# Row maxima 64 steps ahead of the scores instead of 52, and the first stack placed over two DMA queues

## What was changed

LEAD goes from 52 to 64, one whole head. The value products are not touched. In the setup, the stack of head 0 is placed by two queues (queries by sync, keys by GpSimd); the rows of ones of `k_st` move from the sync queue to GpSimd's; the parts of each batch are stored by four DMAs instead of twelve, those of batch 1 inside the loop, after the maxima rows of unit 1; and VectorE computes statistics and variances one group earlier.

```diff
--- before.py
+++ after.py
@@ -32,7 +32,7 @@
 UQ = SEQ // 2
 UNITS = 2 * NHEADS
 STEPS = UNIT * UNITS
-LEAD = 52
+LEAD = 64
 LAG = 3
 PROBS = 3
 PAIR_STEPS = 4 * UNIT
@@ -51,7 +51,7 @@
 VC = DK + 1
 ROUTE_STEPS = 24
 STACK_SEM = 16 * 2 * 2
-DIRECT_SEM = 16 * 2 * 3
+DIRECT_SEM = 16 * 3
 MROW_SEM = 16 * MROWS * 4
 
 
@@ -77,15 +77,13 @@
         sp.dma_start(dst[rows, buf, :].bitcast(F32), src).then_inc(landed[h % STACKS], 16)
 
 
-def place_stack(sp, part, q_st, k_st, h, landed):
+def place_stack(queue, part, w, dst, h, landed):
 
     b, heads = h // HEADS, slice(DK * (h % HEADS), DK * (h % HEADS) + DK)
-    for n, (i, j) in enumerate(PRODUCTS):
+    for n, ij in enumerate(PRODUCTS):
         rows, buf = stack_rows(h, DK * n, DK)
-        sp.dma_start(q_st[rows, buf, :].bitcast(F32), part[0][i][heads, b, :].bitcast(F32)
-                     ).then_inc(landed[h % STACKS], 16)
-        sp.dma_start(k_st[rows, buf, :].bitcast(F32), part[1][j][heads, b, :].bitcast(F32)
-                     ).then_inc(landed[h % STACKS], 16)
+        queue.dma_start(dst[rows, buf, :].bitcast(F32), part[w][ij[w]][heads, b, :].bitcast(F32)
+                        ).then_inc(landed[h % len(landed)], 16)
 
 
 def setup_programs(nc, ctx, io, parts_d, keep, stacks, vh, bank):
@@ -137,7 +135,7 @@
                          "iota_done", "const_out")]
     b_cols, ball_done = sem("b_cols"), sem("ball_done")
     parts_written = [sem(f"parts_written{b}") for b in range(BATCH)]
-    ones_landed = sem("ones_landed")
+    ones_landed, key_placed = sem("ones_landed"), sem("key_placed")
 
     x_t = x.rearrange("b (n p) d -> p (b n) d", p=P)
 
@@ -148,29 +146,19 @@
         for g in range(GROUPS):
             sp.dma_start(xs[:, 4 * g:4 * g + 4, :], x_t[:, 4 * g:4 * g + 4, :]).then_inc(x_landed[g], 16)
 
-        sp.wait_ge(one_set, 1)
-        for h in range(STACKS):
-            for i in range(MROWS):
-                rows, buf = stack_rows(h, ROWS + i, 1)
-                sp.dma_start(k_st[rows, buf, :].bitcast(F32).rearrange("a (c s) -> a c s", s=P), one_rows[:]
-                             ).then_inc(ones_landed, 16)
-        for b in range(BATCH):
-            heads = slice(HEADS * b, HEADS * b + HEADS)
-            for first, groups in ((0, 2), (2, 1), (3, 1)):
-                done = 4 * b + first + groups
-                cols = slice(512 * first, 512 * (first + groups))
-                if b == 0 and first == 3:
-                    sp.wait_ge(ql_done, done)
-                    sp.wait_ge(kl_done, done)
-                    place_stack(sp, part, q_st, k_st, 0, stack_landed)
-                for i, (sq, sk) in enumerate(((qh_done, kh_done), (ql_done, kl_done))):
-                    for w, part_done in ((0, sq), (1, sk)):
-                        sp.wait_ge(part_done, done)
-                        sp.dma_start(parts_d[w, heads, i, :, cols], part[w][i][:, b, cols].bitcast(F32)
-                                     ).then_inc(parts_written[b], 16)
-            if b == 0:
-                sp.wait_ge(parts_written[0], 16 * 4 * 3)
-                load_stack(sp, parts_d, q_st, k_st, 1, stack_landed)
+        sp.wait_ge(ql_done, GROUPS // 2)
+        place_stack(sp, part, 0, q_st, 0, stack_landed)
+        store_parts(sp, 0)
+        sp.wait_ge(parts_written[0], 16 * 4)
+        load_stack(sp, parts_d, q_st, k_st, 1, stack_landed)
+
+    def store_parts(sp, b):
+
+        heads = slice(HEADS * b, HEADS * b + HEADS)
+        for w, part_done in ((0, ql_done), (1, kl_done)):
+            sp.wait_ge(part_done, GROUPS // 2 * (b + 1))
+            for i in range(2):
+                sp.dma_start(parts_d[w, heads, i], part[w][i][:, b, :].bitcast(F32)).then_inc(parts_written[b], 16)
 
     def setup_gpsimd(pool):
         nc.gpsimd.memset(one_rows[:], 1.0).then_inc(one_set, 1)
@@ -218,6 +206,14 @@
 
         for g in range(GROUPS):
             rsqrt(g)
+        pool.wait_ge(kl_done, GROUPS // 2)
+        place_stack(pool, part, 1, k_st, 0, [key_placed])
+        pool.wait_ge(one_set, 1)
+        for h in range(STACKS):
+            for i in range(MROWS):
+                rows, buf = stack_rows(h, ROWS + i, 1)
+                pool.dma_start(k_st[rows, buf, :].bitcast(F32).rearrange("a (c s) -> a c s", s=P), one_rows[:]
+                               ).then_inc(ones_landed, 16)
         constants()
 
     def setup_scalar(act):
@@ -324,13 +320,13 @@
                                     ps_v[g % 2][:].rearrange("p (k h v) -> p k h v", k=4, v=DK),
                                     bias.to_broadcast([P, 4, HEADS, DK]), ALU.add).then_inc(v_done, 1)
 
-        for i in range(-3, GROUPS + 1):
-            in_groups(shifts, i + 2)
-            in_groups(statistics, i + 3)
+        for i in range(-4, GROUPS + 1):
             in_groups(query_low, i - 1)
-            in_groups(moments, i + 3)
+            in_groups(statistics, i + 4)
+            in_groups(moments, i + 4)
+            in_groups(variances, i + 4)
             in_groups(key_low, i - 1)
-            in_groups(variances, i + 3)
+            in_groups(shifts, i + 3)
             if i - 1 == 0:
                 dve.wait_ge(sums_done, 2)
                 dve.wait_ge(vh_one, 1)
@@ -400,8 +396,8 @@
         nc.tensor.transpose(ps_v[1][:, 2 * FT:2 * FT + EXPERTS], b2_sb[:], ident[0:EXPERTS, 0:EXPERTS]
                             ).then_inc(b_cols, 1)
 
-    done = dict(xt=xt_done, q=ql_done, k=kl_done, v=v_done, b_all=ball_done, parts=parts_written, ones=ones_landed)
-    return (setup_sync, setup_gpsimd, setup_scalar, setup_vector, setup_tensor), turn_biases, done
+    done = dict(xt=xt_done, q=ql_done, k=kl_done, v=v_done, b_all=ball_done, parts=parts_written, ones=ones_landed, key=key_placed)
+    return (setup_sync, setup_gpsimd, setup_scalar, setup_vector, setup_tensor), (turn_biases, store_parts), done
 
 
 def main_stage(nc, ctx, io, weights, out, scratch, keep, stacks):
@@ -429,7 +425,7 @@
     blank = sb("blank", [P, 4 * XW])
 
     with ExitStack() as first:
-        programs, turn_biases, done = setup_programs(nc, first, io, parts_d, keep, stacks, vh, bank)
+        programs, (turn_biases, store_parts), done = setup_programs(nc, first, io, parts_d, keep, stacks, vh, bank)
     setup_sync, setup_gpsimd, setup_scalar, setup_vector, setup_tensor = programs
 
     probs = sb("probs", [P, PROBS, 4, 512])
@@ -533,6 +529,8 @@
     def _(sp):
         def load_head(h):
 
+            if h == HEADS:
+                sp.wait_ge(done["parts"][1], 16 * 4)
             if h >= STACKS:
                 sp.wait_ge(score_ps, 2 * UNIT * (h - STACKS + 1))
             load_stack(sp, parts_d, q_st, k_st, h, stack_landed)
@@ -592,8 +590,8 @@
         sp.dma_start(b_d.rearrange("e p w -> p e w"), b_all[:]).then_inc(b_stored, 16)
         for u in range(UNITS):
             load_m_rows(u)
-            if u == 0:
-                sp.wait_ge(done["parts"][1], 16 * 4 * 3)
+            if u == 1:
+                store_parts(sp, 1)
             if u % 2 == 0 and u // 2 + 2 < NHEADS:
                 load_head(u // 2 + 2)
             if u % 4 == 1:
@@ -641,6 +639,7 @@
                 direct = DIRECT_SEM - STACK_SEM if h % STACKS == 0 else 0
                 pe.wait_ge(stack_landed[h % STACKS], STACK_SEM * (h // STACKS + 1) + direct)
             if s == 0:
+                pe.wait_ge(done["key"], DIRECT_SEM)
                 pe.wait_ge(done["xt"], GROUPS)
             if s == 2:
                 pe.wait_ge(done["v"], GROUPS)
```

## The computation

```python
xn = layernorm(x) * gamma + beta
q = (xn @ Wq + bq)...; k = (xn @ Wk + bk)...; v = (xn @ Wv + bv)...      # 8 heads
scores = einsum('bhsd,bhtd->bhst', q, k) / sqrt(dk)
p = softmax(scores, axis=-1)
att = einsum('bhst,bhtd->bhsd', p, v)
x = x + att.reshape(S, B, D, H).sum(axis=-1).reshape(B, S, D)
xf = layernorm(x)
# gate: top 2 of 8 experts, softmax of their logits
h = xf @ W0[e] + b0[e];  g = silu(xf @ W1[e] + b1[e]);  y = (h * g) @ W2[e] + b2[e]
x = x + sum over the two experts of gate * y
```

## The kernel as it stood

| | |
|---|---|
| time, median of 3 runs | 1157.71 us (1147.5 to 1160.19) |
| profiled execution, its own time | 1155.17 us |
| its span in the trace | 1152.5 us |
| TensorE (PE) busy | 1020.9 us (89%) |
| VectorE (DVE) busy | 925.5 us (80%) |
| ScalarE (ACT) busy | 720.8 us (63%) |
| chain that ended last: PE / DVE / ACT / sync queue (SPq) | 62% / 17% / 8% / 4% of the span |
| granted clock of TensorE, mean | 0.947 |

### Its profile

One profiled execution on the slowest core, in us unless ns is written; L12 is line 12 of the kernel. 1 busy time (PEld: TensorE's weight loads), 2 busy tenths in 40 slices (PEclk: granted clock), 3 DMA queues, 4 the chain that ended last, 5 costly groups with the idle time before them and its releaser, 6 DMA issues.

```text
span 1152.5 us, 21135 instructions
## 1 busy us (share of the span) xinstructions
PE 1020.9 (89%) x7511; PEld 573.2 (50%) x7511; DVE 925.5 (80%) x2098; ACT 720.8 (63%) x1367; POOL 293.6 (25%) x340
## 2 busy tenths in 40 slices
PE   5688999899989989999999999999998889999990
PEld 3434444444444444444444444444444667777770
DVE  5685988989798898989987898997861887778873
ACT  5404776667567667767765776775677656666650
POOL 2101111241232124133111411200120364444442
PEclk9856999999899999999998999998999999999995
DMA  5652411241222124223122412200213478666646
GB/s 145 146 172 66 129 61 38 104 112 54 106 69 81 38 104 112 60 110 88 52 56 86 112 53 79 65 3 2 78 41 126 147 219 291 218 217 213 211 132 234
DMA packets 68774, 127.65 MB, mean 111 GB/s; under 512 B 16438, under 2 KB 40958, under 8 KB 64062
## 3 DMA queue, kind: packets, MB, share of 16 engines
q1 hardware_dynamic: 56750, 95.84, 27.8%
q0 software_dynamic: 10368, 29.24, 7.4%
q10 hardware_dynamic: 1552, 1.23, 0.3%
HBM read 72.30 MB, written 52.86 MB: 109 GB/s over the span
## 4 chain that ended last, share of the span: by engine, by line
PE 62%; DVE 17%; ACT 8%; issue 6%; SPq 4%; DMA 2%; POOL 1%; ACTq 1%; POOLq 0%; DVEq 0%
PE bank L683 19%; PE bank L669 18%; DVE blockmax L919 8%; PE bank L651 8%; ACT probs L827 6%; PE bank L728 5%; PE bank L729 4%; PE bank L730 4%; SPq L169 2%; DVE hid_l L1164 1%; DVE hid L1157 1%; PE bank L700 1%; ACT xs L241 1%; DMA x_in<-y_scratch 1%; PE bank L741 1%
## 5 line engine op out<-in xcount | busy, mean ns | idle before, releaser
L919 DVE TENSOR_REDUCE blockmax<-bank 128x1 f32<-128x512 f32 x1024 | 645.8, 681 | 106.1 <-PE bank L651 104.7
L827 ACT ACTIVATE probs<-bank 128x512 f32<-128x512 f32 x1024 | 537.3, 604 | 285.3 <-PE bank L669 285.1
L651 PE MATMUL bank<-k_st,q_st 48*128 48x512 f32 x1024 | 419.3, 473 | 31.7 <-DVE blockmax L919 22.6
L669 PE MATMUL bank<-q_st,k_st 50*128 50x512 f32 x1024 | 395.8, 453 | 38.1 <-ACT probs L827 29.9
L669 PEld LDWEIGHTS bank<-q_st,k_st 50*128 50x128 f32 x1024 | 179.1, 190 | 222.7 <-ACT probs L827 172.6
L683 PE MATMUL bank<-probs,vh 128*17 128x256 f32 x4096 | 279.4, 392 | 0.7 <-ACT probs L827 0.7
L651 PEld LDWEIGHTS bank<-k_st,q_st 48*128 48x128 f32 x1024 | 184.8, 195 | 96.7 <-DVE blockmax L919 82.3
L683 PEld LDWEIGHTS bank<-probs,vh 128*17 128x17 f32 x4096 | 95.6, 98 | 124.2 <-ACT probs L827 41.6
L1306 POOL DMA_INDIRECT y_scratch<-y_row,to_row x92 | 99.1, 1078 | 116.7 <-DVE y_row L1198 94.1
L865 ACT ACTIVATE hid<-bank,b_sb 128x512 f32<-128x512 f32 x92 | 63.3, 688 | 55.0 <-PE bank L730 31.7
L1296 POOL DMA_INDIRECT sorted_scratch<-x_row,slot_i x64 | 62.5, 976 | 134.4 <-DVE slot_i L1048 117.4
(11 more groups left out here) (175 smaller groups left out, 740.1 us busy)
## 6 DMA issues: line engine op xcount, KB each, us to landing
w_sb<-w_scratch SPq DMA_DIRECT2D x23, 1024.0 KB, 6.6
sorted_scratch<-blank SPq DMA_DIRECT2D x8, 2112.0 KB, 7.2
w_scratch<-w_hl POOLq DMA_DIRECT2D x24, 512.0 KB, 3.0
w_sb<-w_scratch SPq DMA_DIRECT2D x23, 512.0 KB, 3.7
w_raw<-in_L_ffn_W_dram POOLq DMA_DIRECT2D x24, 256.0 KB, 5.0
x_sb<-sorted_scratch SPq DMA_DIRECT2D x23, 264.0 KB, 3.6
q_st<-m_parts SPq DMA_DIRECT2D x256, 1.0 KB
q_st<-parts_scratch SPq DMA_DIRECT2D x15, 256.0 KB
```

The costliest lines, as they stand in the source:

```text
L651: nc.tensor.matmul(ps_m[s % 3][:], q_st[rows, buf, q:q + P], k_st[rows, buf, 512 * j:512 * j + 512], start=True, stop=True, tile_position= ...
L669: nc.tensor.matmul(ps_s[s % 3][:], k_st[rows, buf, P * t:P * t + P], q_st[rows, buf, q:q + 512], start=True, stop=True, tile_position=(HAL ...
L827: nc.scalar.activation(probs[:, g % PROBS, j, :], ps_s[s % 3][:], ACT.Exp).then_inc(probs_done, 1)
L919: vec.tensor_reduce(blockmax[:, u % 2, c, j:j + 1], ps_m[s % 3][:], AX.X, ALU.max).then_inc(max_done, 1)
```

## Measured

Faster: a run takes 3.3% less time than it did.

The kernel after takes 1113.59 us (median of 4 runs, 1109.96 to 1126.38) against 1154.38 us for the kernel before on the same chip: a ratio of 0.967, 95% interval 0.957 to 0.977. That is about 41 us less, where 1135 us (1121 to 1148) was forecast.

The account below looks back on a forecast made before the run. Two stretches were taken to matter: the start, to the first score matmul at 90.77 us, and the loop of some 797 us. Savings of 15 + 3 + 1 + 4 = 23 us gave 1135 us, range 1121 to 1148.

Parts of the forecast that it names:

- the serial matmuls: First twelve steps of each head: maxima and scores on one half; four steps 3.05 us, not 2.73; removal saves about 15 us.
- the loop's term of the sum: Loop of 1024 steps: 15 us from ending same-half matmuls in 16 heads, plus an estimated 3 us in head 0.
- The forecast for head 0: First steps of head 0, where at half clock a serial pair costs more: an estimated 3 us added to the gain.
- The rival: Loop: overlapped matmuls make TensorE lose full clock longer; 100 us more costs 32 us, giving 1167 us; slower 0.04.
- The start: Up to the first score: about 1 us net from maxima and their rows, 4 us from the setup.
- the end of the setup set the first max matmul: Setup: variance one group earlier leaves the 4.46 us cycle; estimated 0.5 us off each of eight groups, 4 us.
- the first score would not wait for its maxima rows any more: Start: later batch 1 stores remove the 8.15 us wait; twelve more maxima cost 7.3 us; net about 1 us less.

## Review

### Why the prediction was wrong: the lead moved more than the serial matmuls

The main cause of the outcome is the lead of 64 in the loop. With that one constant changed and nothing else, the kernel took 1117.06 us, a ratio of 0.969; with all of the change but the lead it took 1155.67 us, a ratio of 1.004 (0.999 to 1.009). The whole change gives 1113.59, and the 3.5 us between that and the lead alone lie within the spread of its runs. The direction was forecast rightly; the amount, 23 us, was about half of what came.

The step that failed is the loop's term of the sum. It priced a lead of 64 as the end of the serial matmuls, 15 us, with an estimated 3 us more in head 0, and put nothing for the step at which the maxima are then written, for the even heads or for the clock. In the profiled executions the lead alone took 40 us off the loop (796.3 to 756.2 us), and the whole change 29.6.

In what follows a group is four steps, and each microsecond that TensorE spends at half clock is priced at 0.345 us, an estimate from groups that took 4.17 us at a granted clock of 0.50 and 2.73 at 1.00.

- **Serial matmuls, forecast 0.32 us in three groups in each head, 15 us: right.** The forecast took them from the first twelve steps of a head, where scores and maxima use the same half of the array's rows. At full clock, and in a kernel in which GpSimd's split of the expert weights was kept away from VectorE's write of the maxima, odd heads take 45.2 us at a lead of 52; they take 44.2 at 64: 1.0 us, or 14.5 us in heads 1 to 15. With a lead of 76 the same price turned up at the other end of the head, groups of 3.07 and 3.05 us beside 2.74. The Trainium skill, "TensorE: Matmul & The Clock Gate", section "Part 3: Packing small matmuls — row/col tiling", says that matmuls on different row tiles run concurrently in one array; the trace agrees, with a score and a max matmul that both start at 515.65 us. The forecast for head 0, 3 us on top of its 1 us, was near: it took 50.6 us before, 48.1 after the change and 45.7 with the lead alone; the half clock in it is counted with the clock below.

- **A term that the sum did not have: the write of the maxima and GpSimd's split of the weights, 7 us at equal clock.** A lead sets not only which head the maxima are on; it also sets at which step of a unit of 32 their result is written. At 52 that was step 14, where GpSimd is often splitting weights, and a write of 0.17 us took up to 1.29 us; the group behind it grew by the same amount (4.14 us for 3.01). At 64 it is step 2, and all 32 writes take 0.17 to 0.18 us. Putting the split onto the write at a lead of 64 brought back 27.7 us: the writes grew by 13.1 us and the groups behind them by 16.0, and more time at half clock is priced at 13. But taking the split off the write at a lead of 52 left the time where it was (ratio 0.9998): it gave its 7 us in the groups, while the clock in those runs was 0.942 instead of 0.951 and took about as much.

- **A second missing term, in even heads, 0.4 to 1 us each or 3 to 7 us in all, read from the traces and not isolated by a run.** There the work of a finished pair shares VectorE with the row maxima. With the lead at 64, the group at step 16 falls from 3.41 (already without the meeting of write and split) to 2.77 us and that at step 48 from 3.79 to 3.16, while the one at step 36 rises from 3.19 to 3.82 at full clock, and to about 5.0 where the clock falls (from exponential to exponential). Even heads at full clock and without the meeting go from 52.2 to 52.8 us down to 50.8, of which the serial matmuls are 1.0.

- **The clock, which the forecast had only as its rival: it did not turn against the change.** The rival was that overlapped matmuls lose the full clock for longer. The granted clock of the loop was 0.97 before and 0.96 after, and with the lead alone 0.98. With the lead alone the runs had 97 us at half clock, with before 120; by 0.345 us for each that is 8 of its 37 us. So 14.5 + 7 + 3 to 7 + 8, or 32 to 36 us, of its gain are accounted for. This is an account from the traces and not a measurement of each part: the second term, taken away alone, did not lower the time, the third had no run of its own, and the fourth is an estimate.

- **The start, forecast at 5 us, gave 9.5, but not in the time.** The first exponential came at 82.1 instead of 91.6 us. The forecast let the end of the setup set the first max matmul. By the traces it was rather the landing of the first stack: before, the last matmul of the setup ended at 44.3 us, the last DMA of the stack was issued until 45.6, and the first max matmul started at 50.6, after an idle 6.31 us for which the profile names no cause; after the change that wait was 1.99 us, and the profile names the DMA of the stack's keys as what ended it. The step that was judged rightly, that the first score would not wait for its maxima rows any more, is seen as well. But the kernel with the lead alone, whose first exponential stays at 92.4 us, is only 3.5 us slower than the whole change: its loop is 10.5 us shorter, at 24 us of half clock in the loop instead of 56 (32 x 0.345 = 11). Whether the earlier start causes the lower clock in the loop, or four runs of each happened so, is open. At a lead of 52 the same setup gained nothing. There TensorE waits 8.24 us for the maxima rows of head 1, which stand behind the later store of batch 1 in the sync queue and took 15.8 us to issue instead of 5.9, and then runs at half clock. The whole change has the same queue, with 14.4 us to issue, but 32 steps for it instead of 20, and waits 0.75 us: so the new setup needs the longer lead.

What stays open, then, is when the clock falls. It fell behind the 8.24 us of standing, and in several even heads behind groups of more than 4 us, but other heads with the same groups kept it, and with the split held back two heads lost it behind a group of 3.79.

### What to carry to other kernels

A lead between two pipelined stages sets three things at once: what runs beside what, at which step the results are written, and how long a queue may take to bring them; price all three, and look in the trace for what else is at the step to which they move. Where the clock of an engine has two levels, compare kernels by time and by time at equal clock: here it hid the 7 us that the groups gave when the split was kept off the write, and an estimated 8 of the 37 us of the lead alone are its. And a part that gains nothing alone (the new setup at a lead of 52) may have its gain taken by a wait that another part of the change nearly removes (8.24 us against 0.75).

### What the runs showed of the hardware

A short VectorE instruction can wait for a long one on GpSimd: the 128x32 tensor_scalar from SBUF to SBUF ended with GpSimd's 1.28 us tensor_tensor and took 1.29 us instead of 0.17, while a reduction of a PSUM bank that started at 550.94 us beside the same split took 0.65 us, no more than its mean of 0.68. The Trainium skill, "SBUF — State Buffer", section "Who interferes with whom", states it: tensor_scalar can use the port pair that VectorE shares with GpSimd, the one that comes second waits for the whole instruction, and tensor_reduce never does. The trace agrees on both, though this reduction reads PSUM and so is a mild test. The loop paid the whole length of the wait: the write took 1.12 us more than alone, and the four steps behind it 4.14 us instead of 3.01.
